# A decoder layer on one core: head norms from unrotated heads, key and query copies on other engines, and a new order of four engines behind the cross attention

**Trace summary.** One profiled execution on the slowest core, in us unless ns is written; L12 is line 12 of the kernel. 1 busy time (PEld: TensorE's weight loads), 2 busy tenths in 40 slices (PEclk: granted clock), 3 DMA queues, 4 the chain that ended last, 5 costly groups with the idle time before them and its releaser, 6 DMA issues.

```text
span 340.4 us, 7710 instructions
## 1 busy us (share of the span) xinstructions
PE 299.7 (88%) x3082; PEld 236.8 (70%) x3082; DVE 237.4 (70%) x436; ACT 197.3 (58%) x441; POOL 148.6 (44%) x138
## 2 busy tenths in 40 slices
PE   8789999998989999999999998975686779988981
PEld 5667676675678889888988887853455556665761
DVE  5957633788868888888588789448448463775746
ACT  2756685767567787777488789232731842155130
POOL 5501100000059998998587787088390034006200
PEclk9959999999999999999999999999999999979997
DMA  7300000000000000055000000000000000000000
GB/s 271 161 2 0 1 3 2 0 2 0 2 0 2 3 4 2 4 216 225 4 2 2 2 2 3 2 2 3 0 2 0 0 2 0 2 0 0 0 18 16
DMA packets 1924, 8.17 MB, mean 24 GB/s; under 512 B 344, under 2 KB 600, under 8 KB 1632
## 3 DMA queue, kind: packets, MB, share of 16 engines
q1 hardware_dynamic: 1600, 7.14, 5.4%
q10 hardware_dynamic: 288, 0.53, 0.5%
HBM read 7.41 MB, written 0.26 MB: 23 GB/s over the span
## 4 chain that ended last, share of the span: by engine, by line
PE 68%; DVE 15%; ACT 9%; issue 3%; DMA 2%; POOL 2%; POOLq 1%; SPq 0%; DVEq 0%; ACTq 0%
PE ps L999 13%; PE ps L895 9%; PE ps L882 7%; DVE stats L638 4%; PE ps L884 4%; PE ps L680 4%; PE ps L583 3%; ACT ga_pt L616 3%; PE ps L682 3%; PE ps L681 3%; PE ps L1187 2%; PE ps L1141 2%; DMA ctx_tok<-d_ctx 2%; PE ps L1019 2%; PE ps L431 2%
## 5 line engine op out<-in xcount | busy, mean ns | idle before, releaser
L358 POOL TENSOR_TENSOR probs<-probs,rc 128x768 f32<-128x768 f32 x62 | 89.6, 1467 | 79.4 <-DVE rc L1948 79.4
L1933 DVE TENSOR_REDUCE negmax<-ps 128x1 f32<-128x768 f32 x64 | 59.0, 954 | 17.0 <-PE ps L884 16.8
L1466 ACT ACTIVATE probs<-ps,negmax 128x768 f32<-128x768 f32 x64 | 57.2, 898 | 19.8 <-DVE negmax L1933 19.6
L895 PE MATMUL ps<-ident,probs 64*128 64x64 f32 x768 | 58.6, 225 | 0.9 <-DVE probsT L1942 0.9
L895 PEld LDWEIGHTS ps<-ident,probs 64*128 64x128 f32 x768 | 53.0, 138 | 3.7 <-issue 1.3
L1942 DVE COPY probsT<-ps 128x512 f32<-128x512 f32 x56 | 36.1, 681 | 3.8 <-PE ps L895 3.8
L999 PE MATMUL ps<-probsT,vc 128*64 128x128 f32 x512 | 35.0, 279 | 0.5 <-ACT ot L1498 0.5
L638 DVE TENSOR_REDUCE stats<-ps 128x4 f32<-128x1024 f32 (+1 forms) x24 | 28.2, 1217 | 9.5 <-PE ps L480 6.4
L412 POOL TENSOR_TENSOR xm_lo<-mask_rows,h2T_lo 128x512 fp32r<-128x512 f32 x8 | 14.0, 1757 | 47.0 <-ACT mask_rows L1612 47.0
L882 PE MATMUL ps<-kc_hi,q_hi 64*128 64x512 f32 x64 | 31.2, 488 | 1.3 <-ACT probs L1466 1.3
L999 PEld LDWEIGHTS ps<-probsT,vc 128*64 128x64 f32 x512 | 27.3, 136 | 5.5 <-issue 1.8
(11 more groups left out here) (279 smaller groups left out, 747.9 us busy)
## 6 DMA issues: line engine op xcount, KB each, us to landing
w_raw<-d_we SPq DMA_DIRECT2D x1, 2048.0 KB, 7.8
w_raw<-d_we SPq DMA_DIRECT2D x1, 1024.0 KB, 10.9
wA<-d_a SPq DMA_DIRECT2D x1, 768.0 KB, 4.7
wG<-d_g SPq DMA_DIRECT2D x1, 556.0 KB, 11.8
ctx_tok<-d_ctx SPq DMA_DIRECT2D x1, 512.0 KB, 6.8
wkv_raw<-d_wkv ACTq DMA_DIRECT2D x1, 512.0 KB, 7.2
wkv_raw<-d_wkv SPq DMA_DIRECT2D x1, 512.0 KB, 7.9
xq_w<-d_wq SPq DMA_DIRECT2D x1, 512.0 KB, 8.5
```

Of the source, the lines that this page charges most:

```text
L358: pool.tensor_tensor(p, p, rc[:, k:k + 1].to_broadcast([P, KT * P]), ALU.mult).then_inc(s_done, 1)
L895: return pe.transpose(out, pr[rows, (slot * KT + kt) * P:(slot * KT + kt + 1) * P], ident[rows, rows])
L1466: A.activation(pr[:, slot * 768:slot * 768 + 768], ps[:, 2 * u:2 * u + 2, :].rearrange("p a b -> p (a b)")[:, 0:768], ACT.Exp, bias=negmax ...
L1933: V.tensor_reduce(negmax[:, k:k + 1], ps[:, 2 * u:2 * u + 2, :].rearrange("p a b -> p (a b)")[:, 0:768], X, ALU.max, negate=True).then_inc ...
```

**Timings so far.**

| quantity | value |
|---|---|
| median of 3 runs | 344.09 us (342.13 to 344.87) |
| profiled execution | 342.16 us, span 340.4 us, mean granted TensorE clock 0.978 |
| busy over the span | TensorE 88%, VectorE 70%, ScalarE 58%, GpSimd 44% |
| chain that ended last | TensorE 68%, VectorE 15%, ScalarE 9%, issue 3% |
| last cross attention step (values) | ends at about 222 us |
| first expert matmul | 279.9 us |
| TensorE busy, 220 to 236 us | 10.78 of 16 us |
| TensorE busy, 326 to 340 us | 6.50 of 14 us |

**Reference program.**

```python
x = _layernorm(x + _L0_attn_ref(x, W1, b1, Wp, bp))             # causal self attention, 16 heads of 8
x = _layernorm(x + _L0_xattn_ref(ctx_1024, x, g1, ..., Wout))   # 16 heads of 64, keys: 512 context + 256 own tokens
x = _layernorm(x + _L0_ffn_ref(x, ln1_w, ..., W2, b2))
```

```python
h = rmsnorm(x, ln1_w)
q = (h @ Wq + bq).reshape(batch, seq, NQ, HD)        # 16 heads of 8
k = (h @ Wk + bk).reshape(batch, seq, NKV, HD)       # 4 heads of 8
v = (h @ Wv + bv).reshape(batch, seq, NKV, HD)
q = rmsnorm(apply_rope(q, cos, sin), qn_w)
k = rmsnorm(apply_rope(k, cos, sin), kn_w)
scores = jnp.einsum('bthd,bshd->bhts', q, k) / np.sqrt(HD)     # causal, softmax -> attn
out = jnp.einsum('bhts,bshd->bthd', attn, v)
gate = jax.nn.sigmoid(out @ Wg + bg)
x = x + (out * gate).reshape(batch, seq, DIM) @ Wo + bo
h2 = rmsnorm(x, ln2_w)
top1 = jnp.argmax(h2 @ Wr + br, axis=-1)
u = jnp.einsum('td,edf->tef', xt, W1) + b1           # 8 experts, 128 -> 512
act = u[..., :HID] * jax.nn.sigmoid(u[..., HID:])
y_all = jnp.einsum('teh,ehd->ted', act, W2) + b2
return x + y_all[own expert]
```

**Change tried.** The sums of squares for the query and key norms are taken from the heads ahead of the rotation (ScalarE squares `h` into a buffer of its own), and the scale by `qn` is multiplied in before the norm. The copy of the stacked keys into `kst` goes from ScalarE to VectorE (`f_key_blocks`), the copy of the high query block from VectorE to GpSimd. Zeroing `kst` waits for the last scores of the cross attention and not for its last values. `pe_stacks` for half 0 stands ahead of the last values, and the output projection of half 1 behind them. On all four engines the calls behind the cross attention stand in a new order, among them the values, stacks and scores of the two halves, the gate of half 1 and the experts. The last two tiles share one layer norm. Of the new orders, those of ScalarE and VectorE behind the second half's scores are left out here.

```diff
...
         rq = at("rope_tmp", NT * 160, F, e1 + 2560)
         x2T = at("x2T", NT * D, F, e2 + 4 * KB)
+        hs = at("head_squares", 320, F, e2 + 6 * KB)
+        ssq = st[:, 44:84]
...
                 m = slice(2 * b, 2 * b + 2)
+                q3 = a2.qs[:, 1024 * b:1024 * b + 1024].rearrange("p (n r d) -> p n r d", r=4, d=HD)
+                pool.wait_ge(s_g["hi"], 2 * b + 1)
+                pool.tensor_copy(q3[:, :, 2, :], q3[:, :, 0, :]).then_inc(a2.s_ksplit, 1)
...
             f_k_low(0)
-            pool.wait_ge(s_pv, NS)
+            pool.wait_ge(s_S, 2 * NS)
             pool.memset(a2.kst[:, :].bitcast(F), 0.0).then_inc(s_zero, 1)
-            for e in range(7):
+            for e in range(6):
                 w1_split(e)
             f_swapped(1)
             f_k_low(1)
+            w1_split(6)
             w1_split(7)
             for e in range(4):
...
             pe.wait_ge(a.s_qsplit, b + 1)
             if a is a1:
...
+                pe.wait_ge(a.s_ksplit, 3 * b + 1)
             q_transposes(pe, a, b, bq, a.s_T)
-            pe.wait_ge(a.s_ksplit, b + 1 if a is a1 else 2 * b + 2)
+            pe.wait_ge(a.s_ksplit, b + 1 if a is a1 else 3 * b + 3)
+            if k_free is not None:
+                pe.wait_ge(*k_free)
             if a is a1:
                 pe.wait_ge(s_po, 2 * b + 3)
...
                 if s > 2:
                     x_values(s - 3)
             x_last_turns(NS - 2)
-            x_output(1, 7, range(0, 6))
             x_values(NS - 3)
             x_last_turns(NS - 1)
             x_values(NS - 2)
+            pe_stacks(pe, a2, 0, 2, 4, x_copied(NS - 1, 4))
             x_values(NS - 1)
+            x_output(1, 7, range(0, 6))
+            x_output(1, 7, range(6, NP))
 
 
 
...
                 if e == 0 and b == 1:
-                    pe.wait_ge(g["acTl"], 2)
+                    pe.wait_ge(g["acTl"], i + 1)
                 xx = slice(S * e + P * i, S * e + P * i + P)
                 ww = slice(512 * e, 512 * e + 512)
...
+                            if half == halves[0] and aa is acTl and k == 0:
+                                pe.wait_ge(g["acTl"], t + 1)
                             last = pe.matmul(bank(4 - 4 * (t % 2) + half), aa[:, a0], ww[:, w0],
                                              start=(n == 0), stop=(n == 5))
...
                     last.then_inc(g["y"], 1)
 
-            pe_stacks(pe, a2, 0, 2, 4)
-            x_output(1, 7, range(6, NP))
             pe_scores_shared(pe, a2, 0)
             pe_scores_shared(pe, a2, 1)
-            pe.wait_ge(a2.s_k_ev, 4)
+            pe_scores_shared(pe, a2, 2)
...
-            pe_scores_shared(pe, a2, 2)
             pe.wait_ge(s_xadd, 2)
             f_qkv(1, 7)
             pe_maxrows(pe, a2, 0, 4)
             pe_scoresT_shared(pe, a2, 0)
             pe_scoresT_shared(pe, a2, 1)
             pe_scoresT_shared(pe, a2, 2)
-            pe.wait_ge(a2.s_E, 6)
+            pe_values(pe, a2, 0, 0)
+            pe_values(pe, a2, 0, 1)
             pe_stacks(pe, a2, 1, 0, 2)
-            pe_values(pe, a2, 0, 0)
+            pe_untranspose(pe, a2, 0)
+            f_OtT(0)
             pe_scores_shared(pe, a2, 3)
-            pe_values(pe, a2, 0, 1)
             pe_scores_shared(pe, a2, 4)
-            pe_untranspose(pe, a2, 0)
             pe_scores_shared(pe, a2, 5)
-            f_OtT(0)
             f_gate(0)
             pe_maxrows(pe, a2, 1, 4)
             pe_scoresT_shared(pe, a2, 3)
...
             pe_scoresT_shared(pe, a2, 4)
             f_wo(0)
             pe_scoresT_shared(pe, a2, 5)
+            pe_values(pe, a2, 1, 0)
             f_h2T(0)
-            pe_values(pe, a2, 1, 0)
             f_logits(0)
             pe_values(pe, a2, 1, 1)
             f_mkT(0)
             f_spread(0, 0)
             f_spread(0, 1)
             pe_untranspose(pe, a2, 1)
-            for e in range(2):
-                experts_u(e, 0)
-                experts_u(e, 1)
             f_spread(0, 2)
             f_OtT(1)
-            for e in range(2, 4):
+            f_b2(0)
+            experts_u(0, 0)
+            f_gate(1)
+            experts_u(0, 1)
+            experts_u(1, 0)
+            experts_u(1, 1)
+            experts_u(2, 0)
+            experts_u(3, 0)
+            f_spread(0, 3)
+            experts_u(2, 1)
+            f_gT(1)
+            experts_u(3, 1)
+            f_wo(1)
+            experts_u(4, 1)
+            for e in range(4, 7):
                 experts_u(e, 0)
-                experts_u(e, 1)
-            f_spread(0, 3)
-            f_gate(1)
-            for t in range(2):
-                for e in range(4, NE):
-                    experts_u(e, t)
-                bias_u(t)
-            f_gT(1)
-            f_b2(0)
-            f_wo(1)
+            f_h2T(1)
+            experts_u(7, 0)
+            f_logits(1)
+            bias_u(0)
+            experts_u(5, 1)
+            experts_u(6, 1)
+            f_mkT(1)
+            experts_u(7, 1)
+            f_spread(1, 0)
+            bias_u(1)
             act_T(0)
-            experts_y(0, (0,))
-            f_h2T(1)
-            experts_y(0, (1,))
-            f_logits(1)
+            f_spread(1, 1)
+            experts_y(0)
+            f_spread(1, 2)
+            experts_u(0, 2)
+            f_spread(1, 3)
+            experts_u(1, 2)
             act_T(1)
-            f_mkT(1)
+            experts_u(2, 2)
             experts_y(1, (0,))
-            for j in range(2):
-                f_spread(1, j)
+            experts_u(3, 2)
+            experts_u(0, 3)
             experts_y(1, (1,))
-            for j in range(4):
-                for e in range(2 * j, 2 * j + 2):
-                    experts_u(e, 2)
-                if j < 2:
-                    f_spread(1, j + 2)
+            experts_u(4, 2)
+            experts_u(5, 2)
+            experts_u(1, 3)
+            experts_u(6, 2)
+            experts_u(7, 2)
             bias_u(2)
             f_b2(1)
-            for e in range(NE):
+            for e in range(2, 7):
                 experts_u(e, 3)
-                if e == 5:
-                    act_T(2)
+            act_T(2)
+            experts_u(7, 3)
             bias_u(3)
             experts_y(2)
             act_T(3)
...
             def f_head_squares(b):
-                act.wait_ge(g["rot"], b + 1)
-                w = slice(320 * b, 320 * b + 320)
-                A.activation(rq[:, w], rp[:, w], ACT.Square).then_inc(g["hsq"], 1)
+                act.wait_ge(g["h"], 2 * b + 2)
+                h = a2.h[:, 384 * b:384 * b + 384].rearrange("p (t c) -> p t c", t=2)[:, :, 0:160]
+                A.activation(hs[:, :].rearrange("p (t c) -> p t c", t=2), h, ACT.Square).then_inc(g["hsq"], 1)
 
             def f_head_rms(b):
                 act.wait_ge(g["sq"], b + 1)
-                rstd(rq[:, 320 * b:320 * b + 40], rq[:, 320 * b + 40:320 * b + 80], 1.0 / HD,
-                     e6).then_inc(g["rms"], 1)
+                rstd(ssq, ssq, 1.0 / HD, e6).then_inc(g["rms"], 1)
 
             hq = rp[:, :].rearrange("p (t n d) -> p t n d", t=NT, n=20)
...
-                for j in range(4):
-                    s = slice(32 * j, 32 * j + 32)
-                    k0 = 1024 * b + 256 * j
-                    A.activation(a2.kst[s, k0:k0 + 256], ps[s, bk + 2, 0:256], ACT.Copy).then_inc(a2.s_k_ev, 1)
 
             def f_copy(b, s_in, dst, bk, s_out, **kw):
                 act.wait_ge(s_in, b + 1)
...
                     f_hi(0)
             x_norm_last(NS - 1)
             x_copy(NS - 2)
+            x_copy(NS - 1)
             x_out(NS - 3)
-            x_copy(NS - 1)
             x_out(NS - 2)
+            f_qst(0, 2)
             x_out(NS - 1)
-            f_qst(0, 2)
             ln_rstd(5, 2, 4)
             f_rms(1)
             f_x2T(1, 6)
             act_maxrows(act, a2, 0, 4)
             act_exp(act, a2, 0)
             f_head_squares(1)
+            act_exp(act, a2, 1)
...
                 w = slice(320 * b, 320 * b + 320)
-                V.tensor_tensor(rp[:, w], rp[:, w], rq[:, w], ALU.add).then_inc(g["rot"], 1)
+                n = v(V.tensor_tensor(rp[:, w], rp[:, w], rq[:, w], ALU.add))
+                need(n)
+                return v(V.tensor_tensor(rp[:, w].rearrange("p (t c) -> p t c", t=2),
+                                         rp[:, w].rearrange("p (t c) -> p t c", t=2),
+                                         qn.unsqueeze(1).to_broadcast([P, 2, 160]), ALU.mult))
 
             def f_squares(b):
 
+                dve.wait_ge(g["hsq"], b + 1)
+                V.tensor_reduce(ssq, hs[:, :].rearrange("p (n d) -> p n d", d=HD), X, ALU.add).then_inc(g["sq"], 1)
+
+            def f_scale(b, n):
                 w = slice(320 * b, 320 * b + 320)
-                dve.wait_ge(g["hsq"], b + 1)
-                ssq = st[:, 44:84]
-                n = v(V.tensor_reduce(ssq, rq[:, w].rearrange("p (n d) -> p n d", d=HD), X, ALU.add))
                 need(n)
```

(158 more changed lines are left out.)

**Effect.** Run time went down by 2.5%.

The changed kernel takes 334.44 us (median of 4 runs, 332.32 to 336.84) against 343.11 us before (4 runs); the ratio is 0.9751, 95% interval 0.971 to 0.9791. That is 8.7 us less, where 6.6 us were forecast. The profiled execution of the changed kernel is the slowest of its four, 336.84 us with a span of 335.0 us at a mean clock of 0.968, while the fastest had 0.981; so its trace shows 5.4 us of the gain. Times are medians of fast runs: one of the four with the old expert stage put back, 344.98 us, was in a slower state and is left out.

A forecast was written before the change was run, and what follows sets the result against it. The prediction held that behind the cross attention no engine is full: TensorE leads but stands still in short waits behind small chains. Terms 1.5 + 1 + 0.5 + 1.2 + 2.5 = 6.7 us, from 344.1 to about 337.5 us, range 332 to 342.5.

The forecast's parts named there:

- the gate: Gate behind the second half's score rounds: it starts earlier and TensorE's wait for the gated heads goes, 1.2 us.
- the handoff: From cross attention to first scores: four key copies leave the path as VectorE copies keys beside ScalarE's query copy, about 1.5 us.
- the head norms: Second half's heads: squares from unrotated heads run beside the rotation, so its query stack is ready sooner, 1 us.
- Experts: Expert stage: 5 us open on TensorE, of which the new interleaving was given 2.5 us.
- Score rounds of half 1: Second half's three score rounds: maxima follow each other, but rounds start later and VectorE gains key copies; net perhaps 0.5 us.

**Why the time fell into the forecast range, and why not from where the forecast said.**

The direction was right, and 334.44 us lies in the range of 332 to 342.5, 3.1 us below the 337.5 that were forecast. The main cause is the new order of the expert stage: the stage became 5.1 us shorter, twice the 2.5 us that it was given in the sum. Of the other terms the gate came near, the handoff and the head norms missed, and one gain was not in the sum. A piece below is measured in the traces from one operation to the next one named.

- **Experts (forecast 2.5 us, measured 5.1): the mis-sized step.** The forecast saw 5 us of idle TensorE there and gave the new order half of it, with no reason for the half. From the first mask spread to the last expert product the stage fell from 56.73 to 51.67 us, and TensorE's idle time up to the last expert bias from 6.0 to 1.1 us, with the same 187 matmuls. What does it is that the second half's router is run, its masks spread and its expert inputs made while TensorE still works on the first half, so that matmuls of tiles 2 and 3 stand ready between the first half's activations, transposes and second products. With only these masks, and the matmuls behind them, put back late, the kernel took 339.8 us. Up to the last expert bias the stage then took 49.43 us, against 49.24 before and 44.69 in the changed kernel: there the first half's new order and the early gate and router of the second half bring nothing by themselves, since without masks no matmul of the second half can start. The other 0.5 us of the 5.1 lie behind the last bias, where the second products of the last tile start on the high halves of the activation (a wait of 0.47 us) and not only once the low ones are there (0.93 us before). The Trainium skill, "Perfetto Trace Analysis", section "Optimization Strategy", says that where the most contended engine changes over time, interleaving the regimes may help; the trace agrees that interleaving helps, with 4.9 us of idle TensorE removed, though TensorE was the busiest engine of the stage before (43.20 of 49.24 us) and after (43.58 of 44.69). Whether the masks alone would do it without the interleaved matmuls was not tried.
- **Handoff to the first scores (forecast 1.5 us, measured 0.4 at full clock, and a loss of 1.2 in the profiled run): missed.** The four key copies left the path, but the same change set the whole output projection, 3.84 us, between the last values and the first scores, and left TensorE idle for 1.8 us of 214 to 218 us, where three quarters of the projection had filled the waits. These waits also grew: zeroing the key blocks earlier puts GpSimd's 1.81 us beside VectorE's scaling of the last probabilities, which took 2.18 us and not 0.62 (2.22 with the earlier zeroing alone in the kernel before), so the copies that TensorE waits for begin at 214.34 us and not at 213.44. The forecast counted neither. From the last cross exponential to the first scores it took 14.12 us before, 13.70 with this order at full clock, 15.30 when the clock fell to 0.50 at 218 us, and 13.20 with three quarters of the projection put back ahead; that kernel took 333.11 us. What a later zeroing would give back in the changed kernel was not tried.
- **Head norms from unrotated heads (forecast 1 us): missed.** The heads did not set this time. In the kernel before, the parts of the second half's heads were all ready at 246.04 us, and TensorE began to transpose them at 247.24 us, behind a wait of 1.4 us for the first half's last exponential. In the changed kernel the squares do run beside the rotation, but the heads are ready later, at 247.10 us: ScalarE makes their high parts behind the last exponentials, at 245.59 us, where it made them at 244.65 us between two of them. From the shift transposes of half 0 (the negative row maxima, transposed) to the key stack transposes of half 1 it takes 12.07 us before and 11.98 after, for another reason: the waits for exponentials fell from 3.2 to 0.5 us, and in their place stand both value products of the first half, 2.93 us, which before came behind the stacks.
- **Score rounds of half 1 (forecast 0.5 us): right in kind, not measured by itself.** The scores start later, behind the first half's averages, and the maxima follow each other, as forecast. From the key stack transposes to the shift transposes of half 1, 13.36 us became 12.36 where the clock stayed up (the kernel with the projection put back), and 13.70 in the profiled run, whose clock read 0.50 from 252 to 254 us. But the value products left this piece for the one before it, so only both pieces together say what was won: 25.43 us became 24.39 at full clock, 1.0 us where norms and rounds were given 1.5.
- **Gate (forecast 1.2 us, measured 0.9): right.** From the second half's shift transposes to the first half's output weights it took 6.92 us before and 6.01 after, and the wait for the gated heads fell from 1.2 to 0.3 us.
- **GpSimd ahead (not in the forecast, measured 1.0).** Zeroing the key blocks behind the last cross scores lets GpSimd's weight splits end before VectorE's small operations. The piece from the first scores to the shift transposes fell from 10.01 to 8.97 us; with this one line changed in the kernel before it fell to 8.84 us, and the kernel took 341.6 us against 342.81.

The pieces add up to 0.4 + 1.0 + 0.9 + 5.1 + 1.0 = 8.4 us, less 0.3 us that the end of the kernel became longer, near the measured 343.11 - 334.44 = 8.7. They come from traces of several kernels, the attention ones at full clock and the expert stage with a stretch at half clock, so the agreement proves little by itself. With the old expert stage alone put back, the kernel took 338.91 us, 3.6 less than before. With the new expert stage alone in the kernel before it took 339.52 us, 3.0 less: the stage took 51.63 us, but the clock fell in the attention part ahead of it. That the time lies in the range is in part luck: the sum gave 1.9 us too much to handoff, norms, rounds and gate, and 3.6 us too little to the experts and to GpSimd.

**What to carry to other kernels.**

Where a stage is bound by an engine that waits in short gaps, count the gaps of the whole stage and ask which later work could stand in them and what has to be ready for it: here the masks made early, with the matmuls that they set free, were worth 4.6 of the 5.1 us, and the rest of the reordering little without them. Before a term is given to a faster chain, look at whether that chain ends last: the heads stood ready 1.2 us before TensorE took them. Moving a block of matmuls away from the path can empty a wait that it filled; look at what stood idle beside it. And read what an engine off the path does to the one on it: GpSimd's work, moved earlier, made some of VectorE's operations shorter where it had been, and one longer where it went.

**What the runs showed of the hardware.**

**VectorE slows beside GpSimd, by operation.** The cast of 128x32 took 0.54 us with GpSimd's weight splits running and 0.20 without, the difference with two SBUF inputs 0.54 and 0.22, two products of 128x128 1.10 and 0.59, the difference of 8x512 for the expert biases 1.78 and 0.67; a reduction from PSUM took the same. The scaling of 128x768 took 0.62 us in the kernel before and 2.22 us beside GpSimd's zeroing, ending 0.4 us behind it (214.16 and 213.74 us). It goes the other way too: GpSimd's masked product of 128x512 took 1.28 us where VectorE's own had ended before and 1.77 to 1.80 where both started together. The Trainium skill, "GPSIMD Engine Reference", section "Specifications", says that GpSimd's SBUF interfaces are shared with VectorE and contend with instructions in a 2-port mode or with two SBUF inputs; the trace agrees for the differences with two SBUF inputs, and which mode the cast, the products and the scaling ran in no run shows.

**The clock falls behind short waits, and not each time.** With TensorE idle for 1.8 us of 214 to 218 us, the clock fell to 0.50 in the changed kernel and stayed at 1.00 in the one with the old expert stage, whose code is the same there. In the changed kernel it also falls at the start of the expert stage, behind the waits for `maskT` and `ga_otok` (0.7 us each; us, busy PE, PEld, DVE, ACT, POOL, granted clock, DMA share, GB/s):

```profile
278.00:280.00 2.00, 1.28 (x5) 0.75 (x6) 0.97 (x5) 0.18 (x1) 2.00 (x2) 0.77 0.00 0
280.00:282.00 2.00, 2.00 (x7) 1.58 (x7) 1.02 (x2) 0.20 (x1) 0.41 (x1) 0.50 0.00 0
282.00:284.00 2.00, 2.00 (x8) 1.73 (x7) 0.42 (x1) 0.14 (x1) 0.00 (x0) 0.50 0.00 0
284.00:286.00 2.00, 2.00 (x6) 1.60 (x5) 1.66 (x2) 0.76 (x2) 1.16 (x1) 0.52 0.00 0
```

A clock of 0.50 is 1.2 of 2.4 GHz; an expert matmul followed the one before by 0.43 us there and by 0.23 us later. About 6 us at half clock are some 3 us (an estimate from these rows) that the new order still loses. Runs of the changed kernel differ by 4.5 us, 332.32 at a mean clock of 0.981 and 336.84 at 0.968.
